# Gates made as rows, values centred by TensorE, tanh left in its accumulator, and a new order of all engines, in a fused decoder layer

### What is the reference?

```python
def step(state, t):                      # block 1: a gated recurrence, 64 steps
    inp_t, gate_t, u_t = t
    s = jnp.tanh(state @ A.T + u_t)
    s = gate_t * s + (1.0 - gate_t) * inp_t
    return (s, s)
...
ig = einsum('bsf,hf->bsh', concat([q, k, v]), igate_w) + igate_b     # block 2, k = v = ctx; 4 heads of 32
fg = einsum('bsf,hf->bsh', concat([q, k, v]), fgate_w) + fgate_b
log_fg = jax.nn.log_sigmoid(fg)
cs = jnp.cumsum(log_fg, axis=2)
log_D = cs - swapaxes(cs_shift) + swapaxes(ig)      # lower triangle, -inf above
max_log_D = jnp.max(log_D, axis=-1, keepdims=True)
D = jnp.exp(log_D - max_log_D)
C = (qh @ kh.T / sqrt(DH)) * D
normaliser = jnp.maximum(abs(sum(C)), jnp.exp(-max_log_D))
h = (C / (normaliser + EPS)) @ vh
h_norm = (h - mean(h)) / jnp.sqrt(var(h) + LN_EPS) * (1.0 + out_w)
...
h = relu(masked @ w1[e] + b1[e])                    # block 3: one of two experts by argmax
expert_out = h @ w2[e] + b2[e]                      # masked: rows of the other expert are zero
shared = relu(xf @ sw1 + sb1) @ sw2 + sb2           # and a shared expert of the same size
```

### Which lines change?

The gate products take zero-padded gate weights (32 columns for four gates) as weights and the tokens as moving data, add the queries' and the context's share in the accumulator, and leave each gate as a row. `ctx_copy`, `ctx_gates`, `ctx_gates_out`, `gates_bias`, `log_sigmoid` and `rows` go; `gates_out` comes, and ScalarE takes the absolute value with the bias straight from the accumulator. The rows lie at every 32nd partition and the scans run on 128 partitions in place of 16. The values are made by a product of the transposed context with a centring matrix (`v_mm`), copied out by ScalarE (`v_out`); `value_means` and `values` go. The tanh of a recurrence step is written back into its accumulator and VectorE reads it there. `PLAN` is new as a whole (1,132 slots in place of 1,174), and 32 fill products are left of 35.

```diff
-    "ctx_copy": (90, 284, 303, 465, 216, 272, 371, 412),
-    "ctx_gates": (198, 298, 312, 474, 220, 279, 403, 443),
-    "gates": (270, 367, 503, 620, 730, 823, 914, 1004),
-    "scans": (288, 393, 524, 657, 748, 839, 928, 1019),
-    "value_means": (13, 83, 147, 190, 264, 317, 361, 459),
+    "gates": (264, 345, 472, 587, 691, 785, 877, 960),
+    "scans": (279, 368, 488, 600, 705, 794, 887, 971),
+    "v_mm": (30, 61, 145, 217, 271, 314, 335, 406),
+    "v_out": (38, 79, 152, 229, 278, 322, 347, 420),
+    "gates_out": (273, 354, 481, 595, 699, 791, 884, 967),
...
-            def values(q):
-
-                pool.wait_ge(v_mean_ready, q + 1)
-                pool.tensor_tensor(v_ones[:, 4 * q:4 * q + 4, :, 0:DH].rearrange("p n h d -> p (n h) d"),
-                                   ctx_nat[:, q % 4].rearrange("p n (h d) -> p (n h) d", h=NH),
-                                   v_mean[:, q].unsqueeze(2).to_broadcast([P, NTL * NH, DH]), ALU.subtract).then_inc(v_ready, 1)
...
+                    for m in range(NTL):
+                        sp.dma_start(row_scratch[g % 2, :, NH * m:NH * m + NH].rearrange("b r s -> r b s"),
+                                     nm_rows[SH * m:SH * m + NH, g % 2]).then_inc(nm_stored, 16)
+                    sp.wait_ge(nm_stored, 16 * NTL * (g + 1))
...
+            pool.wait_ge(p_rstd, 2)
+            for h in range(NH):
+                then(pool.memset(centre[DH * h:DH * h + DH, DH * h:DH * h + DH], -1.0 / DH))
+            settle()
+            then(pool.memset(row_pick[:], 0.0))
+            settle()
+            then(pool.tensor_tensor(centre[:], centre[:], ident[:], ALU.add))
+            settle()
+            for m in range(NTL):
+                then(pool.tensor_copy(row_pick[SH * m:SH * m + SH, NH * m:NH * m + NH], ident[SH * m:SH * m + SH, SH * m:SH * m + NH]))
+            settle()
+            pool.memset(gw_rows[:], 0.0).then_inc(pool_zero, 1)
             pool.memset(v_ones[:, :, :, DH:DH + 1], 1.0).then_inc(pool_zero, 1)
-            pool.wait_ge(pool_zero, 6)
+            pool.memset(lf_rows[:, :, :, 0:1], 0.0).then_inc(pool_zero, 1)
+            pool.memset(a_rows[:, :, :, 0:1], NEG).then_inc(pool_zero, 1)
+            for t in (q_heads, c_diag, a_cols):
+                pool.memset(t[:], 0.0).then_inc(pool_zero, 1)
+            pool.wait_ge(pool_zero, 7)
...
+            def v_out(q):
+                act.wait_ge(v_done, q + 1)
+                if q == 0:
+                    act.wait_ge(pool_zero, 2)
+                act.activation(v_ones[:, 4 * q:4 * q + 4, :, 0:DH].rearrange("p n h d -> p (n h) d"),
+                               ps_l1[0][:].rearrange("p (n d) -> p n d", d=DH), ACT.Copy).then_inc(v_ready, 1)
+
             def step(t):
                 act.wait_ge(pre_ready, t + 1)
                 col = (t % CT) * NB
-                act.activation(th[:, t % 2, :], ps_pre[t // CT % 2][:, col:col + NB], ACT.Tanh).then_inc(th_ready, 1)
+                act.activation(ps_pre[t // CT % 2][:, col:col + NB], ps_pre[t // CT % 2][:, col:col + NB], ACT.Tanh).then_inc(th_ready, 1)
...
-                    act.wait_ge(gates_ready, g + 1)
-                    then(act.activation(abs_f[:], g_f[:], ACT.Abs))
+                    act.wait_ge(gates_done, g + 1)
+                    if g == 0:
+                        act.wait_ge(rest_copied, 3)
+                    else:
+                        act.wait_ge(scans_ready, g)
+                    act.activation(abs_f[:], ps_mix[:, 0:P], ACT.Abs, bias=bias_cols[:, NK + 3:NK + 4]).then_inc(abs_ready, 1)
+                    act.wait_ge(abs_ready, g + 1)
+                    then(act.activation(abs_f[:], abs_f[:], ACT.Exp, scale=-1.0))
                     settle()
-                    then(act.activation(exp_f[:], abs_f[:], ACT.Exp, scale=-1.0))
-                    settle()
-                    act.activation(ln_f[:], exp_f[:], ACT.Ln, bias=1.0).then_inc(ln_f_ready, 1)
+                    act.activation(ln_f[:], abs_f[:], ACT.Ln, bias=1.0).then_inc(ln_f_ready, 1)
...
+            def v_mm(q):
+                pe.wait_ge(ctx_t_ready, q + 1)
+                if q == 0:
+                    pe.wait_ge(pool_zero, 1)
+                bank_free()
+                for k in range(NTL):
+                    last = pe.matmul(ps_l1[0][:, k * P:(k + 1) * P], ctx_t[:, 8 * q + 2 * k:8 * q + 2 * k + 2, :].rearrange("p b t -> p (b t)"),
+                                     centre[:], start=True, stop=True)
+                last.then_inc(v_done, 1)
+                turned[2] += 1
...
-                    pe.wait_ge(th_ready, CT * (c - 1))
+                    pe.wait_ge(w_ready, CT * (c - 1))
...
+                    b0, h0 = first_batch(g), SH * half(g)
                     pe.wait_ge(q_t_ready, g + 1)
-                    for m in range(NTL):
-                        last = pe.matmul(ps_mix[:, 8 * m:8 * m + 8], q_t[:, BPT * m:BPT * (m + 1), :].rearrange("p b s -> p (b s)"),
-                                         gw_t[:, 0, :], start=True, stop=True)
+                    if g < NBG:
+                        pe.wait_ge(ctx_t_ready, 2 * g + 2)
+                    if g == 0:
+                        pe.wait_ge(gw_rows_ready, 1)
+                    for j in range(2):
+                        for k in range(2):
+                            for m in range(NTL):
+                                src = q_t[:, BPT * m:BPT * (m + 1), :] if k == 0 else ctx_t[:, b0 + BPT * m:b0 + BPT * (m + 1), h0:h0 + SH]
+                                last = pe.matmul(ps_mix[SH * m:SH * m + SH, j * P:(j + 1) * P], gw_rows[:, k, j, :], src,
+                                                 start=(j == 0 and k == 0), stop=(k == 1), skip_group_check=True)
                     last.then_inc(gates_done, 1)
-                for g in at("ctx_gates", n):
-                    mix_free("ctx_gates", g)
-                    pe.wait_ge(ctx_g_ready, ctx_no(g) + 1)
-                    if g == 0:
-                        pe.wait_ge(gw_kv_ready, 1)
-                    for m in range(NTL):
-                        last = pe.matmul(ps_mix[:, 8 * m:8 * m + 8], ctx_g[:, BPT * m:BPT * (m + 1), :].rearrange("p b s -> p (b s)"),
-                                         gw_kv[:], start=True, stop=True)
-                    last.then_inc(ctx_gates_done, 1)
-                for g in at("rows", n):
-                    mix_free("rows", g)
-                    pe.wait_ge(log_f_ready, g + 1)
-                    pe.transpose(ps_mix[0:R, 0:P], log_f[:].rearrange("p k h -> p (k h)"), ident[:])
-                    pe.transpose(ps_mix[0:R, P:2 * P], g_i[:].rearrange("p k h -> p (k h)"), ident[:]).then_inc(rows_done, 1)
...
-                                  a_rows[:, g % 2, b, 1:SH + 1], ident[0:R, 0:R], start=True, stop=True)
-                    pe.transpose(ps_mix[:, 320:320 + R], nmc_rows[:, g % 2].rearrange("r b s -> r (b s)"),
-                                 ident[0:R, 0:R]).then_inc(a_done, 1)
+                                  a_rows[:, g % NBG, b, 1:SH + 1], row_pick[:], start=True, stop=True)
+                    pe.matmul(ps_mix[:, 320:320 + R], nmc_rows[:, g % 2].rearrange("r b s -> r (b s)"), row_pick[:],
+                              start=True, stop=True).then_inc(a_done, 1)
...
-            def value_means(q):
-                dve.wait_ge(ctx_loaded[q], 16)
-                then(dve.reduce_sum(v_sum[:, q], ctx_nat[:, q % 4].rearrange("p n (h d) -> p (n h) d", h=NH), AX_X))
-                settle()
-                dve.tensor_scalar(v_mean[:, q], v_sum[:, q], 1.0 / DH, None, ALU.mult).then_inc(v_mean_ready, 1)
-
             def step(t):
                 dve.wait_ge(th_ready, t + 1)
-                dve.scalar_tensor_tensor(w2n[:, t, :], neg_tg[:, t, :], 1.0, th[:, t % 2, :],
+                col = (t % CT) * NB
+                dve.scalar_tensor_tensor(w2n[:, t, :], neg_tg[:, t, :], 1.0, ps_pre[t // CT % 2][:, col:col + NB],
                                          ALU.subtract, ALU.mult).then_inc(w_ready, 1)
...
+                    by_gate = "p (j h) -> p j h"
+                    then(dve.tensor_copy(gw_rows[:, 0, :, 0:NH], gw_t[:, 0, :].rearrange(by_gate, j=2)))
+                    dve.tensor_tensor(gw_rows[:, 1, :, 0:NH], gw_t[:, 1, :].rearrange(by_gate, j=2), gw_t[:, 2, :].rearrange(by_gate, j=2),
+                                      ALU.add).then_inc(gw_rows_ready, 1)
...
-                for g in at("gates_bias", n):
-                    dve.wait_ge(gates_done, g + 1)
-                    if g >= 1:
-                        dve.wait_ge(rows_done, g)
-                    pre = ps_mix[:, 0:8 * NTL].rearrange("p (k g) -> p k g", g=8)
-                    dve.wait_ge(ctx_gates_ready, ctx_no(g) + 1)
-                    then(dve.tensor_tensor(g_i[:], pre[:, :, NH:], ctx_gates[:, g, :, NH:], ALU.add))
-                    dve.tensor_tensor(g_f[:], pre[:, :, 0:NH], ctx_gates[:, g, :, 0:NH], ALU.add).then_inc(gates_ready, 1)
-                for g in at("ctx_gates_out", n):
```

(204 more changed lines are left out.)

110 lines of the change are left out of this document (11 added, 99 removed), and 78 rows, old and new, of the table PLAN.

### What does the profiler show before the change?

The page is one execution under the profiler, slowest core; times in us unless marked ns, Lnnn a source line. Parts: engine busy times, 40 slices in busy tenths (PEclk is TensorE's granted clock), DMA queues, the critical chain, the costliest instruction groups (busy, mean ns, idle before and its releaser), DMA issues. The chain is left out here.

```text
span 340.1 us, 6099 instructions
## 1 busy us (share of the span) xinstructions
PE 311.0 (91%) x2070; PEld 225.3 (66%) x2070; DVE 229.5 (67%) x732; ACT 154.2 (45%) x322; POOL 150.6 (44%) x146
## 2 busy tenths in 40 slices
PE   1999998879786999899999999999999999999993
PEld 1886777769664886576666667756766755765661
DVE  2467557786858797878758778877867887736000
ACT  2455422631461248164655545544445354544541
POOL 3642116635446367233547752561764165071200
PEclk9999997987876999999999999999999999999998
DMA  4443412321002000400032020120002003100011
GB/s 122 143 127 108 148 48 63 94 65 31 2 0 66 0 2 0 97 22 12 0 94 54 12 63 16 48 64 3 0 31 66 2 0 95 33 0 1 0 34 31
DMA packets 24241, 15.24 MB, mean 45 GB/s; under 512 B 2809, under 2 KB 21778, under 8 KB 24210
## 3 DMA queue, kind: packets, MB, share of 16 engines
q1 hardware_dynamic: 24210, 14.84, 16.0%
HBM read 12.67 MB, written 2.16 MB: 44 GB/s over the span
## 5 line engine op out<-in xcount | busy, mean ns | idle before, releaser
L904 PE MATMUL ps_l<-hid,w_sb 128*128 128x512 f32 x192 | 93.8, 599 | 0.0
L693 ACT ACTIVATE hid<-ps_l,bias_cols 128x512 f32<-128x512 f32 x96 | 65.3, 686 | 53.2 <-PE ps_l L895 44.0
L893 PE MATMUL ps_l<-x_hi,w_hi 128*128 128x512 f32 x96 | 53.7, 559 | 0.1
L904 PEld LDWEIGHTS ps_l<-hid,w_sb 128*128 128x128 f32 x192 | 34.0, 189 | 19.8 <-issue 14.6
L622 ACT ACTIVATE th<-ps_pre 128x64 f32<-128x64 f32 x64 | 14.3, 223 | 59.5 <-PE ps_pre L818 58.5
L895 PE MATMUL ps_l<-x_hi,w_lo 128*128 128x512 f32 x96 | 37.8, 394 | 0.0
L894 PE MATMUL ps_l<-x_lo,w_hi 128*128 128x512 f32 x96 | 37.7, 392 | 0.0
L818 PEld LDWEIGHTS ps_pre<-neg_tg,a_neg 128*128 128x128 f32 x126 | 21.5, 193 | 16.1 <-DVE neg_tg L1093 12.4
L1093 DVE SCALAR_TENSOR_TENSOR neg_tg<-neg_tg,th 128x64 f32<-128x64 f32 x64 | 19.3, 301 | 17.6 <-ACT th L622 17.2
L818 PE MATMUL ps_pre<-neg_tg,a_neg 128*128 128x64 f32 x126 | 23.9, 272 | 6.4 <-DVE neg_tg L1093 5.4
L893 PEld LDWEIGHTS ps_l<-x_hi,w_hi 128*128 128x128 f32 x96 | 18.1, 189 | 11.5 <-issue 6.4
(11 more groups left out here) (176 smaller groups left out, 595.0 us busy)
## 6 DMA issues: line engine op xcount, KB each, us to landing
arg<-row_scratch SPq DMA_DIRECT2D x16, 256.0 KB, 3.9
x_tb<-in_x SPq DMA_DIRECT2D x16, 128.0 KB, 2.9
ctx_nat<-in_ctx SPq DMA_DIRECT2D x8, 256.0 KB, 3.1
x_g<-in_x SPq DMA_DIRECT2D x32, 64.0 KB, 2.1
out_x<-x SPq DMA_DIRECT2D x32, 64.0 KB, 1.8
w_sb<-in_L_ffn_w SPq DMA_DIRECT2D x1, 512.0 KB, 4.5
w_nat<-in_L_ffn_w SPq DMA_DIRECT2D x1, 512.0 KB, 5.3
w_sb<-in_L_ffn_sw SPq DMA_DIRECT2D x1, 256.0 KB, 3.4
```

The source lines that it names most:

```text
L693: act.activation(hid[:, m % 3, :], ps_l1[k % 2][:], ACT.Relu, bias=bias_cols[:, k:k + 1]).then_inc(hid_ready, 1)
L893: pe.matmul(ps_l1[k % 2][:], w1_hi[:, e, col:col + P], x3_hi[:, e, :], start=True, stop=False)
L904: pe.matmul(ps_l2[:], w2_sb[:, k, :], hid[:, n % 3, :], start=(k == 0), stop=(k == NK - 1)).then_inc(l2_done, 1)
```

### What were the times without the change?

| what | before |
|---|---|
| time, median of three | 342.52 us |
| time of the profiled execution | 341.88 us |
| its span | 340.1 us |
| mean granted TensorE clock | 0.96 |
| TensorE products busy | 311.0 us (91%) |
| TensorE weight loads busy | 225.3 us (66%) |
| VectorE busy | 229.5 us (67%) |
| ScalarE busy | 154.2 us (45%) |
| GpSimd busy | 150.6 us (44%) |
| TensorE products busy in 0-40, 40-80, 80-130, 130-340 us | 31.7, 35.2, 43.0, 201.1 us |
| granted clock in 40-80, 80-130, 130-180 us | 0.88, 0.85, 1.00 |

### What did the forecast say?

The prediction took TensorE's work (busy 311.0 us) to count first: 342.5 us, less 8.2 us of TensorE work, less 2 us of waits, plus 1 us for the tanh read and early waiting, gives 333 us, range 323 to 342 us.

### Did it help?

Faster: a run takes 3.6% less time than it did.

The changed kernel takes 329.78 us (median of four runs, 329.07 to 330.47) against 342.14 us for the kernel before in the same comparison (four runs, 340.03 to 343.93): a ratio of 0.964, 95% interval 0.958 to 0.970. Its profiled execution took 330.47 us with a span of 328.7 us.

The account below looks back on a forecast made before the run.

Parts of the forecast that it names:

- the TensorE sum: TensorE products: 20.4 us of old products and 1.9 of fillers out, 4.9 centring and 9.2 gate products in, 8.2 us less.
- The premise above the sum: Whole kernel: TensorE, busy 311.0 us, is far above VectorE and ScalarE, so TensorE work removed counts first.
- 2 us for shorter waits in the early stage: First 130 us: work taken off VectorE and GpSimd overlaps with TensorE, so only about 2 us for shortened waits.
- The tanh read from the accumulator: Recurrence step on VectorE: a cost, in 1 us taken off for it and for early saving where TensorE sometimes waits anyway.
- The relief of VectorE and GpSimd: Value means, context copies, small scan copies and mean subtraction go; all overlaps with TensorE, only about 2 us counted.
- The rival, narrow products that do not overlap: Gate products at 153 ns each, 19.6 us for 9.2; with 2 us early delay about 347 us; slower by over 1%: 0.11.

### Why was the prediction right, and for which reasons it was not?

- **The time.** 333 us was forecast with a range of 323 to 342; 329.8 us was measured. The direction held. That the size came out near is luck: the forecast took 8.2 us from TensorE's work and about 1 us net from waits, and the measured split is 2.5 us of work and 8.8 us of waits and clock, so two errors of about the same size cancelled.
- **The main cause.** The gain is made before the first hidden block, which starts 12.9 us earlier (108.3 in place of 121.2 us). Of the 11.4 us by which the span fell, 6.6 us come from less TensorE work at the half clock (19.6 us of busy time at the lower level before, 6.3 now; the 6.6 us are estimated as half the difference), 2.2 us are idle time and 2.5 us are work. What brings it is the new order together with the new operations for which it was made: all new operations in the old order took 343.3 us, no faster than the 341.9 us of the kernel before beside them, and in the new order one part undone took most of the gain away, 339.6 us with the tanh put back into SBUF and 338.1 us with the old centring, against 329.8 us with all parts. That these parts pay in another order made for them, or that another order without them would not, is not shown.
- **The step that failed: the TensorE sum.** The forecast priced 32 centring products at 4.9 us, from transposes of the same shape, and 128 narrow gate products at 72 ns, from 256 score products in 18.4 us. But an fp32 product is recorded here as two instructions and a transpose as one, as the rows before could tell: the 35 fillers stand there as 70. The 32 centring products are 64 instructions and took 9.7 us, the 128 gate products are 256 and took 13.0 us, and the 256 score instructions had been 128 products. With 20.4 us of old products and 2.7 us of fillers taken out, 22.7 us put in and 1.4 us more for the pick of rows, which the forecast left out, the 8.2 us that were counted as saved become 1.0 us more by the lines, and 2.5 us saved when all work is taken at the full clock. The premise above the sum, that the TensorE work removed is what counts first, failed with it, as the next point shows.
- **The term that was too small: 2 us for shorter waits in the early stage.** It was worth 8.8 us, 6.6 by the clock and 2.2 by idle time. The profile before had shown what lay there, a granted clock of 0.85 between 80 and 130 us, and the forecast gave it no term. That the clock and the waits can weigh more than work was shown by leaving out the 32 filler products, which feed nothing: TensorE had about 12 us less to do at full clock, and the kernel took 337.0 us, 7.2 us more, with 27.3 us of busy time at the lower level in place of 6.3 and 35.2 us idle in place of 26.9. The Trainium skill, "TensorE: Matmul & The Clock Gate", section "What's actually happening", says that "the default state is throttled, and activity releases the throttle"; this agrees.
- **The tanh read from the accumulator was counted as a small cost. It was a gain.** VectorE's step then reads only one input from SBUF, and GpSimd no longer holds it up: the longest of 64 steps fell from 1.93 to 0.22 us, and the median did not rise (0.225 to 0.221 us). Alone, in the old kernel and order, this took 337.0 us in place of 341.9: TensorE's idle time fell from 29.1 to 24.7 us. But the clock fell four times, as before, so the thought that the held-up steps cause the clock's falls was wrong for the old order; in the new order, with the tanh put back into SBUF, it fell three times in place of once.
- **The relief of VectorE and GpSimd was held to overlap.** In the new order it did not: with the value means back on VectorE and GpSimd, TensorE had less work (293.6 us at the full clock in place of 298.6) and the kernel was 8.3 us slower, with 37.3 us idle in place of 26.9. In its longest wait, 5.0 us, VectorE takes value means for 0.84 us in the middle of a normalisation that TensorE needs. The slots had been made for the centring products, so part of the 8.3 us may belong to them.
- **The rival, narrow products that do not overlap, did not come.** Feared were 153 ns for each narrow product, 19.6 us in all. 256 instructions of 273 to 279 ns took 13.0 us, 51 ns each, or 102 ns for each of the 128 products.
- **What stays open.** No order was made for the old operations afresh, so how much a new order alone would give is not shown, and in the old order the new operations' places were chosen by hand. The new order also places the fillers anew; whether other places for the fillers alone would have kept the old kernel's clock up was not tried. The gate rows have no price: with the old gates in the new order the kernel took 361.9 us, and how much of that comes from the place found for the copy of the context (7.9 us of TensorE's waits) is not known.

### What carries over to other kernels?

Where every engine runs a fixed order, a part of a change can't be priced by its own durations: it pays by the waits that the whole order has left. Here all new operations together gave nothing in the old order, while undoing the tanh or the centring alone cost 8 to 10 us in the new one, whose slots had been made for them. Before adding up TensorE products, divide their busy time by the number of products in the program, not by the count of the row, and look at the granted clock of each stage: a stage at 0.85 has a term of its own. Where a short VectorE step lies on a chain and GpSimd is busy beside it, one input in the accumulator can take the step out of GpSimd's way, as it did here (longest step 0.22 in place of 1.93 us).

### What was not expected of the hardware?

VectorE seems to be held up also by GpSimd operations that only write. In the kernel after, four normalisations with input and output in SBUF take 4.36 us beside two memsets (timeline: start, length):

```profile
14.13 1.84 POOL L534 MEMSET q_heads<- 128x2048 f32 x1
14.15 4.36 DVE L1075 TENSOR_SCALAR x_tb<-x_tb,mv_tb,rstd_tb 128x128 f32<-128x128 f32 x4
...
15.90 1.82 POOL L534 MEMSET c_diag<- 128x2048 f32 x1
...
18.57 0.90 PE L754 MATMUL ps_l<-ident,x_tb 128*128 128x128 f32 x4 [3.72 <-DVE x_tb L1075]
```

In the kernel before, the two memsets were over to within 0.15 us when the same normalisations began, and these took 1.11 us:

```profile
11.10 1.81 POOL L539 MEMSET q_heads<- 128x2048 f32 x1
...
12.84 1.81 POOL L539 MEMSET c_diag<- 128x2048 f32 x1
...
14.51 1.11 DVE L1061 TENSOR_SCALAR x_tb<-x_tb,mv_tb,rstd_tb 128x128 f32<-128x128 f32 x4
```

So it is the change that moved the memsets there, by putting GpSimd's work for the centring matrix and the pick of rows ahead of them. In the changed kernel TensorE waits 3.72 us for the normalisations, before it did not wait for them, and the one fall of its clock that is left while it works begins at 18.8 us, right behind. Moving these memsets was not tried.
